# The FFN's token shift as two DMAs, b2 as a row of w2, and the norm's three parts at other places in the order

**Profile.** How to read it: one execution, slowest core, us unless ns; L and a number is a source line. 1 busy time by engine, 2 the same in 40 slices (tenths; PEclk the granted TensorE clock), 3 DMA queues, 4 the chain that set the end, 5 groups by cost and what they waited for, 6 DMA issues and landing times.

```text
span 764.7 us, 13763 instructions
## 1 busy us (share of the span) xinstructions
PE 614.6 (80%) x5096; PEld 458.9 (60%) x5096; DVE 470.5 (62%) x980; ACT 362.3 (47%) x650; POOL 419.0 (55%) x291
## 2 busy tenths in 40 slices
PE   4606987985889684776599979999799998898867
PEld 3405776775778442554477665767557675566654
DVE  7697652327358431468658965689856788656153
ACT  2101545356644332345377636567554775535322
POOL 3467720010781148865688884478963888732220
PEclk9957999999999677898789989999989999899999
DMA  9930575476574001101001110011100110102001
GB/s 277 293 122 14 161 200 169 140 186 194 159 221 138 4 7 35 27 16 29 15 15 23 29 23 15 15 23 23 29 15 13 25 23 15 29 2 56 1 1 28
DMA packets 41143, 53.74 MB, mean 70 GB/s; under 512 B 5059, under 2 KB 29430, under 8 KB 41078
## 3 DMA queue, kind: packets, MB, share of 16 engines
q1 hardware_dynamic: 39030, 48.67, 23.3%
q0 software_dynamic: 2048, 4.20, 1.8%
HBM read 36.22 MB, written 9.18 MB: 59 GB/s over the span
## 4 chain that ended last, share of the span: by engine, by line
PE 51%; DVE 16%; POOL 12%; DMA 9%; ACT 4%; issue 4%; SPq 3%; DVEq 0%; POOLq 0%; ACTq 0%
PE ps L1446 10%; DMA arena<-slot_rows 8%; PE ps L1615 6%; POOL rn L792 4%; PE ps L1703 4%; PE ps L1591 3%; PE ps L1583 3%; PE ps L1858 3%; PE ps L1846 3%; PE ps L1847 3%; PE ps L1655 3%; POOL arena L799 2%; POOL arena L773 2%; POOL rstd L728 2%; PE ps L1683 2%
## 5 line engine op out<-in xcount | busy, mean ns | idle before, releaser
L1446 PE MATMUL ps<-cst,arena 128*128 128x128 f32 x782 | 128.8, 298 | 88.0 <-POOL arena L799 44.2
L1446 PEld LDWEIGHTS ps<-cst,arena 128*128 128x128 f32 x782 | 95.1, 150 | 129.8 <-POOL arena L799 47.0
L792 POOL TENSOR_TENSOR rn<-ssq,cst 128x16 f32<-128x16 f32 x32 | 94.5, 2953 | 34.8 <-DVE ssq L1295 34.3
L786 POOL TENSOR_TENSOR arena<-arena,tabs 128x512 f32<-128x512 f32 x64 | 95.2, 1508 | 9.8 <-ACT arena L897 9.8
L799 POOL TENSOR_TENSOR arena<-arena,rn 128x1024 f32<-128x1024 f32 x32 | 66.6, 2081 | 43.3 <-DVE arena L1286 39.4
L1277 DVE TENSOR_TENSOR arena<-arena,tabs 128x1024 f32<-128x1024 f32 x32 | 47.0, 1470 | 43.1 <-ACT arena L897 43.1
L1615 PE MATMUL ps<-wqkv,arena 128*128 128x512 f32 x128 | 65.6, 638 | 2.8 <-ACT arena L885 2.0
L897 ACT ACTIVATE arena<-ps 128x1024 f32<-128x1024 f32 x32 | 32.9, 1027 | 73.0 <-PE ps L1615 73.0
L961 ACT ACTIVATE arena<-ps,arena 128x128 f32<-128x128 f32 x184 | 52.6, 369 | 19.9 <-PE ps L1583 19.8
L955 ACT ACTIVATE arena<-ps,arena 128x128 f32<-128x128 f32 x46 | 21.0, 456 | 66.3 <-PE ps L1446 66.3
L751 POOL TENSOR_TENSOR arena<-arena 128x1152 f32<-128x1152 f32 x16 | 35.6, 2249 | 30.6 <-DVE arena L1147 27.9
(11 more groups left out here) (189 smaller groups left out, 1330.2 us busy)
## 6 DMA issues: line engine op xcount, KB each, us to landing
arena<-in_pack SPq DMA_DIRECT2D x46, 515.0 KB, 3.9
arena<-arena SPq DMA_DIRECT2D x56, 130.0 KB, 2.3
slot_rows<-arena SPq DMA_DIRECT2D x2, 1472.0 KB, 12.3
arena<-slot_rows SPq DMA_DIRECT2D x46, 64.0 KB, 3.7
out_rows<-arena SPq DMA_DIRECT2D x46, 64.0 KB, 3.4
wqkv<-in_L_ffn_wqkv SPq DMA_DIRECT2D x1, 1536.0 KB
x<-in_x SPq DMA_DIRECT2D x4, 256.0 KB, 5.2
out<-x SPq DMA_DIRECT2D x4, 256.0 KB, 2.6
```

Source lines behind the costliest of these rows:

```text
L786: last = g.tensor_tensor(o[:, :, :, a:a + HD], q[:, :, :, c:c + HD], bc(tabs[:, l, 1, t, :, a:a + HD], 2, H1), ALU.mult)
L792: g.tensor_tensor(rn[:, b % 2], ssq[:, b % 2], mhalf, ALU.pow).then_inc(rn_ready, 1)
L1446: return nc.tensor.transpose(dst, src, ident)
```

**Old kernel.**

| | before |
|---|---|
| median of the runs | 763.42 us |
| the profiled execution, its own time | 766.54 us |
| its span | 764.7 us |
| PE / PEld busy | 614.6 us (80%) / 458.9 us (60%) |
| DVE busy | 470.5 us (62%) |
| ACT busy | 362.3 us (47%) |
| POOL busy | 419.0 us (55%) |
| chain that ended last | PE 51%, DVE 16%, POOL 12%, DMA 9% |
| mean granted TensorE clock | 0.92 of full speed |
| 425 to 475 us: PE, POOL busy, clock | 43.18 us, 38.33 us, 0.93 |
| 475 to 520 us: PE, POOL busy, clock | 43.35 us, 28.19 us, 1.00 |

**Computes.**

```
def shift_token(t):
    t1, t2 = jnp.split(t, 2, axis=-1)
    t2 = jnp.pad(t2, ((0, 0), (1, 0), (0, 0)))[:, :-1]
    return jnp.concatenate([t1, t2], axis=-1)

def _layer(x, wqkv, qs, ksc, wo, lg, lb, w1, b1, w2, b2):
    h = shift_token(x)
    ...                                  # qkv, l2norm, rotary, windowed attention -> o
    x = x + o @ wo
    h = shift_token(x)
    mu = h.mean(-1, keepdims=True)
    var = h.var(-1, keepdims=True)
    h = (h - mu) / jnp.sqrt(var + 1e-05) * lg + lb
    h = h @ w1 + b1
    a, g = jnp.split(h, 2, axis=-1)
    h = a * jax.nn.gelu(g, approximate=False)
    x = x + h @ w2 + b2
    return x
```

**Modification.** The upper half of the shifted features is written by two DMAs from `xn` to `hn` (SyncE's queue) instead of three products with shift matrices and a copy out of PSUM; the first token's row is cleared by a memset. b2 becomes row 86 of the last slice of `w2`, met by a row of ones in `hid`. The shift stands one step earlier, the norm is in three entries, and GpSimd's `inverse_norms` stands ahead of the entries called early.

```diff
-    "POOL": (("early", 0), ("inverse_norms", 1), ("scale", 1), ("rotate2", 0)),
+    "POOL": (("inverse_norms", 1), ("early", 0), ("scale", 1), ("rotate2", 0)),
...
             for u in range(U):
-                at_step(s + u, "late", "shift", p * U + u, l)
+                at_step(s + u - 1, "late", "shift", p * U + u, l)
+                at_step(s + u, "late", "ffn_stats", p * U + u, l)
+                at_step(s + u + 1, "early", "ffn_power", p * U + u, l)
+                at_step(s + u + 1, "early", "normed", p * U + u, l)
                 at_step(s + 2, "late", "normed_T", p * U + u, l)
...
+                sp.dma_start(w2[HC[-1][1]:HC[-1][1] + 1, l, 2], A["L1_ffn_b2"][l:l + 1]).then_inc(layers_loaded, 16)
...
+                def shift(b, l):
+                    f, u = fb(l, b), b % U
+                    sp.wait_ge(y_updated, tile_number(b, l, T - 1) + 1)
+                    if f >= U:
+                        sp.wait_ge(hnT_done, f - U + 1)
+                    else:
+                        sp.wait_ge(x_l1, U)
+                    h, half = hn[:, u].rearrange("p (t d) -> p t d", t=T), P // 2
+                    sp.dma_start(h[1:P, :, half:P], xn[0:P - 1, b, :, half:P]).then_inc(h_shifted[u], 16)
+                    sp.dma_start(h[0:1, 1:T, half:P], xn[P - 1:P, b, 0:T - 1, half:P]).then_inc(h_shifted[u], 16)
...
 # GpSimd, "shift"
                         pool.wait_ge(y_updated, tile_number(i, l, T - 1) + 1)
-                        if f >= 2:
-                            pool.wait_ge(hnT_done, f - 1)
+                        if f >= U:
+                            pool.wait_ge(hnT_done, f - U + 1)
                         else:
                             pool.wait_ge(x_l1, U)
-                        hs = hn[:, s].rearrange("p (t d) -> p t d", t=T)
-                        g.tensor_copy(hs[:, :, 0:P // 2], xn[:, i, :, 0:P // 2]).then_inc(h_first, 1)
-                        pool.wait_ge(h_shifted, f + 1)
-                        pool.wait_ge(h_first, f + 1)
-                        g.tensor_tensor(xn[:, i], xn[:, i], bc(b2l[:, l], 1, T), ALU.add).then_inc(y_b2, 1)
-                        rsqrt_var(i, 2 + l)
+                            g.memset(hid[:, u, 2 * N:3 * N], 1.0).then_inc(hid_marked, 1)
+                        h = hn[:, u].rearrange("p (t d) -> p t d", t=T)
+                        g.tensor_copy(h[:, :, 0:P // 2], xn[:, i, :, 0:P // 2]).then_inc(h_first, 1)
+                    if name == "ffn_power":
+                        rsqrt_var(i, 2 + rest[0])
...
 # VectorE
-                    if name == "shift":
-                        dve.wait_ge(h_shifted, f + 1)
-                        dve.wait_ge(h_first, f + 1)
-                        v.tensor_copy(hn[:, s].rearrange("p (t d) -> p t d", t=T)[:, :, P // 2:P],
-                                      ps[:, SHIFT_BANK[s], 0:N // 2].rearrange("p (t d) -> p t d", t=T)).then_inc(h_second, 1)
-                        dve.wait_ge(h_second, f + 1)
-                        norm_stats(i, lambda t: tiles(hn, s, t))
-                    if name == "normed_T":
+                    if name == "ffn_stats":
+                        l, u = rest[0], i % U
+                        dve.wait_ge(h_shifted[u], 16 * 2 * (l * PAIRS + i // U + 1))
+                        step(v.memset(tiles(hn, u, 0)[0:1, P // 2:P], 0.0))
+                        settle()
+                        dve.wait_ge(h_first, fb(l, i) + 1)
+                        norm_stats(i, lambda t: tiles(hn, u, t))
+                    if name == "normed":
                         s = i % 2
                         norm_apply(2 + rest[0], i, lambda t: tiles(hn, s, t), lambda t: tiles(hn, s, t)).then_inc(hn_ready, 1)
...
                         dve.wait_ge(ffn_done, f + 1)
-                        dve.wait_ge(y_b2, f + 1)
...
 # TensorE
-                    if name == "shift":
-                        pe.wait_ge(y_updated, tile_number(i, l, T - 1) + 1)
-                        mm(h2[:, 0:1], next_row, half[:, 0:1], start=True, stop=True)
-                        mm(h2[:, 1:T], next_row, half[:, 1:T], start=True, stop=False)
-                        mm(h2[:, 1:T], carry_row, half[:, 0:T - 1], start=False, stop=True).then_inc(h_shifted, 1)
...
                             for j, (_, n) in enumerate(HC):
+                                n += j == 2
                                 last = mm(cols(ps[:, bank, :], t), hid[0:n, i % 2, j * N + t * P:j * N + (t + 1) * P], w2[0:n, l, j, :],
```

More of the change, by code:

```diff
@@ L42 @@
 NEG = -1.0e30
[L45 to L48, removed]
+C_ID, C_CAUSAL, C_HM, C_IOTA, C_MHALF, C_NHB = 0, 128, 256, 272, 280, 296
+C_LESS, C_FULL, C_TILE = 424, 488, 496
+NC = 520
+NR, NCV = 776, 20
 def shape_constants(np):
@@ L57, in shape_constants @@
     c[:, C_HM:C_HM + H0] = p // D0 == np.arange(H0)[None, :]
-    c[:, C_NEXT:C_NEXT + P] = p + 1 == k
-    c[:, C_CARRY:C_CARRY + P] = (p == P - 1) & (k == 0)
     c[:, C_IOTA:C_IOTA + E] = np.arange(E)[None, :]
@@ L300, in build @@
         headmask = cst[:, C_HM:C_HM + H0]
-        next_row = cst[:, C_NEXT:C_NEXT + P]
-        carry_row = cst[:, C_CARRY:C_CARRY + P]
         identb = sb("identb", [P, P], BF16)
@@ L318, in build @@
         bvo = rows[:, 520:776].rearrange("p (i d) -> p i d", i=2)
-        b2l = rows[:, 776:1032].rearrange("p (l d) -> p l d", l=L)
         lncol = colv[:, 0:2]
@@ L528, in build @@
         wo_done = sem("wo_done"); y_updated = sem("y_updated")
-        h_shifted = sem("h_shifted"); h_first = sem("h_first"); h_second = sem("h_second"); hn_ready = sem("hn_ready")
+        h_shifted = [sem(f"h_shifted{u}") for u in range(U)]; h_first = sem("h_first"); hid_marked = sem("hid_marked"); hn_ready = sem("hn_ready")
         hnT_done = sem("hnT_done"); hnT_ready = sem("hnT_ready")
         g_done = sem("g_done"); a_done = sem("a_done"); gelu1_done = sem("gelu1_done"); hid_ready = sem("hid_ready")
-        ffn_done = sem("ffn_done"); y_b2 = sem("y_b2"); y_final = sem("y_final")
+        ffn_done = sem("ffn_done"); y_final = sem("y_final")
         out_ready = sem("out_ready")
@@ L599, in make_tables @@
                                     bc(headmask, 2, D0), ALU.mult).then_inc(tabs_made, 1)
-        N_CONSTS, N_FIRST, N_PROJ, N_L1, N_LAYERS = 16 * 2, 16 * 5, 16 * 3, 16 * 4, 16 * (2 + L * 4)
+        N_CONSTS, N_FIRST, N_PROJ, N_L1, N_LAYERS = 16 * 2, 16 * 5, 16 * 3, 16 * 4, 16 * (2 + L * 5)
         ov = out.rearrange("b (t p) d -> p b t d", p=P)
@@ L614, in build @@
         V_BANK, Q_BANK, K_BANK, OT_BANK, WO_BANK = 1, 4, 5, 0, 2
-        SHIFT_BANK, HNT_BANK, OUT_BANK, STATE_BANK = (3, 3), (6, 7), (6, 7), (3, 7)
+        HNT_BANK, OUT_BANK, STATE_BANK = (6, 7), (6, 7), (3, 7)
         HIDDEN_BANKS = ((0, 1), (6, 7), (4, 5))
@@ L714, in _ @@
                         values_before(i, *rest)
+                    if name == "shift":
+                        shift(i, *rest)
                     if name == "final":
@@ L848, in _ @@
                         l = rest[0]
-                        f, s = fb(l, i), i % 2
+                        f, u = fb(l, i), i % U
                         pool.wait_ge(y_updated, tile_number(i, l, T - 1) + 1)
-                        if f >= 2:
-                            pool.wait_ge(hnT_done, f - 1)
+                        if f >= U:
+                            pool.wait_ge(hnT_done, f - U + 1)
                         else:
                             pool.wait_ge(x_l1, U)
-                        hs = hn[:, s].rearrange("p (t d) -> p t d", t=T)
-                        g.tensor_copy(hs[:, :, 0:P // 2], xn[:, i, :, 0:P // 2]).then_inc(h_first, 1)
-                        pool.wait_ge(h_shifted, f + 1)
-                        pool.wait_ge(h_first, f + 1)
-                        g.tensor_tensor(xn[:, i], xn[:, i], bc(b2l[:, l], 1, T), ALU.add).then_inc(y_b2, 1)
-                        rsqrt_var(i, 2 + l)
+                            g.memset(hid[:, u, 2 * N:3 * N], 1.0).then_inc(hid_marked, 1)
[3 more added lines that the diff above has]
+                        rsqrt_var(i, 2 + rest[0])
             @block.scalar
@@ L1407, in _ @@
                         updated(i, *rest)
-                    if name == "shift":
-                        l = rest[0]
-                        f, s = fb(l, i), i % 2
-                        dve.wait_ge(h_shifted, f + 1)
-                        dve.wait_ge(h_first, f + 1)
-                        v.tensor_copy(hn[:, s].rearrange("p (t d) -> p t d", t=T)[:, :, P // 2:P],
-                                      ps[:, SHIFT_BANK[s], 0:N // 2].rearrange("p (t d) -> p t d", t=T)).then_inc(h_second, 1)
-                        dve.wait_ge(h_second, f + 1)
-                        norm_stats(i, lambda t: tiles(hn, s, t))
-                    if name == "normed_T":
+                    if name == "ffn_stats":
[6 more added lines that the diff above has]
+                    if name == "normed":
                         s = i % 2
@@ L1423, in _ @@
```

(13 more changed lines are left out.)

**After the run.** New time over old: 1.0414, so slower.

The changed kernel takes 796.99 us (median of 4 runs, 794.43 to 801.89) against 763.79 us before on the same chip: a ratio of 1.0414, 95% interval 1.037 to 1.0458. The forecast was 750 us, range 741 to 758. The profiled execution took 801.89 us, its span is 800.1 us.

The account below looks back on a forecast made before the run. GpSimd's chain was taken to set the pace where an FFN starts beside attention tiles; 7.6 us of scaling waits, 3 of normed-row waits, 3 of products and about 1 in the tail, near 14.5, discounted to 13.5: 750 us, range 741 to 758.

Parts of the forecast that it names:

- The DMA has a whole step to land in: In the feature shift: the DMA replacing TensorE's shift has a whole step to finish; no time was given for it.
- New on VectorE is little, but step two now holds a norm's application beside statistics: On VectorE: little work is added, though step two gets a norm's application beside statistics; no separate size was given.
- About half of each wait stays: On TensorE, rounds: of 15.2 us waiting for GpSimd's scaling 7.6 goes; of 4.6 us for normed rows 3 goes.
- the sum of 13.5 us: Whole kernel: gains near 14.5 us, 13.5 after a discount for the extra memset and waits on the update.
- TensorE's wait for the scaling: In the three rounds: TensorE waits 15.2 us in 6 times for GpSimd's scaling; half goes, 7.6 us.
- TensorE's wait for the normed rows: In the three rounds: TensorE waits 4.6 us for the FFN's normed rows, of which 3 us goes.
- products removed: On TensorE: three product groups fewer per shift, about 1.0 us, six times in the rounds; of 6 us 3 shows.
- About 1 us in the tail: In the tail, where the second shift stood behind other products: a gain of about 1 us.
- The way to the other side: Waits for the update on GpSimd and the DMA queue cost over 2 us in six steps: 766 us, slower, chance 0.04.

**Why the prediction was wrong.**

The prediction said 750 us, faster, by 13.5 us; measured were 796.99 against 763.79 us. Two causes made the kernel slower, of nearly the same size: the shift's DMA of 127 partitions lands late and VectorE stands still for it (2.9% of the time), and the norm's application, moved ahead in VectorE's list, falls beside GpSimd's products and is stretched by them, four operations from 1.1 to 4.6 us (2.8%). Each was taken away alone on the chip.

**"The DMA has a whole step to land in": this step failed, in both its halves.** The first half is the DMA's own time, for which the prediction had no term. The main DMA covers 127 partitions. VectorE was released 9.5 us after its issue, and the small DMA behind it was held 6.5 us in the queue. As VectorE works its list in order, it stood still 24.2 us in the three rounds. Written as two DMAs of 112 and 15 partitions, with the same 508 pieces of 256 B, the hold is gone, the wait is 7.1 us in all, and the kernel goes from 1.0414 of the time before to 1.0123. Written as two of 113 and 14 it is back at 1.037 with a wait of 21.8 us. So it is neither the bytes nor the number of pieces nor the number of DMAs, but the partition count. The packets show why: over the 7.6 us in which the pieces of the 127-partition DMA moved, they took 7.7% of 16 DMA engines' time, 1.2 engines on average; as 112 and 15 they took 33.9% over 2.0 us, 5.4 engines. The Trainium skill has the rule in "DMA: Bandwidth & Descriptors", section "Why a DMA increments its semaphore by 16 and not by 1": a DMA is spread over the largest number of engines up to 16 that divides the outer dimension, and 127 partitions put all on one. By that rule 112 partitions get 16 engines, 15 get 15 and 113 get one, and the traces agree: the entry behind the DMA of 127 is held 6.5 us, the two of 113 and 14 take 6.6 us in the queue, and the two of 112 and 15 take 1.8 us.

The other half: there was no whole step. The rows were final at 427.74 us, but SyncE issued the DMA at 434.79, since its list has a copy of values ahead of it that waits for products of the next step. The trace of before shows it too: there the same tile is updated at 422.82 us and the copy of values leaves at 429.17 (SyncE waits 371.1 us in 30 times for these products over the span). VectorE was ready for the shifted rows at 436.42 us. So 7 of the 8.7 us of slack went to the queue. By an estimate from these rows, the slow DMA issued at 427.74 would have landed at 437.2 us and cost 0.8 us of waiting in place of 7.8; a kernel with the DMA ahead of the copy of values was not run. The late issue is also why even the fast DMA is still waited for by 2 to 3 us a round: there too it left 7.0 us after the update (419.92 and 426.96 us).

**"New on VectorE is little, but step two now holds a norm's application beside statistics": this had no term of its own in the sum, and cost 2.8%.** In the kernel before, four operations of 0.34 us, each begun before the last had ended, took 1.1 us. In the early place four took 4.6 us in four of the six entries and 3.0 in two, ahead of the softmax's maximum, and so on the chain; ScalarE's exponentials and TensorE's projection then waited for VectorE (22.9 us for the projection alone, 2.3 before). Over 1.1 us an entry that makes 18 us, an estimate from these durations, most of the 21 us that came back when only the application was moved to its late place, from 1.0414 to 1.0133. Cut to 4 of 128 columns in the early place, the four operations still took 4.5 us, and the time stayed (1.0114 against 1.0123 of the kernel before, both with the DMA as 112 and 15). So their time is a wait inside the operation, and it comes with GpSimd's elementwise products beside them: in the changed kernel's tail, where GpSimd is idle, four operations in the same early place took 1.11 us. The Trainium skill describes it in "SBUF — State Buffer", section "Who interferes with whom": VectorE and GpSimd share a pair of ports that one of them holds for a whole instruction, and tensor_scalar between SBUF operands can need it. The trace agrees for the products: the first of four began 0.2 us into a scaling of 2.05 us and took 1.9 us, and the last ended 0.3 us after GpSimd's second product. It does not agree for the power: in the late place GpSimd runs its power for the attention's norms (456.45 to 459.39 us before), and beside that the eight took 2.13 us in all (457.72 to 459.85), as much as in the tail of the kernel with both faults repaired, where GpSimd is idle. The power does not stretch them, the products do; no run shows why the two differ.

**"About half of each wait stays", and the sum of 13.5 us: near in the total once the two faults are gone, not in each term.** With the DMA as 112 and 15 and the application in its late place the kernel takes 752.42 against 767.94 us, 2.0% less. TensorE's wait for the scaling is 8.3 us where it was 15.2, which is the half forecast; with the slow DMA it stayed at 24 us, wherever the application stood. TensorE's wait for the normed rows was to fall from 4.6 to 1.6 us. With the application early it does nearly vanish (0.5 us, once), but at the price above; with the application late it is 9.1 us. So that gain was not had, and other terms (products removed, steps of 9.1 in place of 13.6 us between the transposes behind the scaling) made up for it. These were not separated by a run, so that the total comes near 13.5 us is in part luck.

**"About 1 us in the tail": wrong in sign.** From the end of the update of the last but one tile to the end of the span it is 43.9 us before (720.83 to 764.7) and 45.7 us after (754.38 to 800.1), 1.8 us longer. There too VectorE waits for the DMA, 2.8 us. With both faults repaired it is 43.7 us (705.50 to 749.2), a gain of 0.2 in place of 1.

**The way to the other side** was given as waits for the update on GpSimd and in the DMA queue, over 2 us in each of six steps, with a chance of 4% and 766 us. Six times 2 us is 12 us, which does not overtake a gain of 13.5; 766 us asks for 2.7 us a step. The place was near, the DMA queue, but the mechanism was another, and the loss was 33 us where this way had 3, because nothing was said of how long the DMA itself takes. A new step on the path that has no row in the trace asks for a wide range.

The effects add up about: the DMA's 2.9% and the application's 2.8%, taken from 1.0414, give 0.984; measured with both repaired is 0.9804. In the kernel before, with the shift left on TensorE, the norm's new places alone cost 2.0%, net of what the earlier power gives. TensorE's clock followed: granted 0.92 over 436 to 480 us before, 0.81 with both faults, 0.96 with both repaired.

**What to carry to other kernels.**

A shift by one partition makes a DMA of 127 partitions. Write it as 112 and 15, the split that was fast here, and look at how long the next entry is held in the queue; 113 and 14 gained almost nothing (1.037 against 1.0414). Before moving a short VectorE operation, look at what GpSimd runs at the new place: beside GpSimd's products a tensor_scalar took 1.3 to 1.9 us in place of 0.34, once for each product that ran. And a DMA is issued when its queue gets there: read the queue's own waits before counting on slack.

**What the runs showed of the hardware that was not expected.**

- 508 pieces of 256 B from SBUF to SBUF released VectorE 9.5 us after issue as one DMA of 127 partitions, and 3.6 us after the first issue (426.96 to 430.59) as 112 and 15.
- The queue is held behind the long DMA: an entry of three pieces took 6.5 us to leave behind it, and 0.76 us behind the two of 112 and 15.
- A VectorE tensor_scalar of 4 columns took 277 ns at least and 1870 ns at most, nearly as much as one of 128 columns (1929 ns at most): beside GpSimd's products the width hardly plays a part.
- Eight of 128 columns beside GpSimd's power (2.9 us for 16 columns) ran unstretched, 2.13 us in all: not every GpSimd instruction holds them up.
